# A weight piece's bias column: copied by ScalarE beside the upper halves, in place of GpSimd

## The chip, the cores and the metric

The kernel runs on one core of one Trainium2 chip. The metric is the device time of one execution in microseconds (us): the median of three runs, and beside it one execution taken by the hardware profiler. The engines are called by the profile's names: PE (TensorE, matmuls; PEld are its weight loads), DVE (VectorE), ACT (ScalarE), POOL (GpSimd), SP (SyncE, here the issuer of most transfers). L1458 is line 1458 of the kernel before.

## The reference

Four layers run over 4 x 1024 tokens of width 512: an attention over 64 context keys per batch, a mixture MLP, a second attention, and a normalising last layer. The change touches the MLP alone:

```python
xf = layernorm(x).reshape(-1, D)                       # 4096 x 512
top1 = argmax(softmax(xf @ gate_w.T))                  # one of 2 experts
masked = xf[None] * one_hot(top1).T[:, :, None]
h = relu(einsum('end,edh->enh', masked, w1) + b1[:, None, :])        # 512 -> 2048
routed = (einsum('enh,ehd->end', h, w2) + b2[:, None, :]).sum(axis=0)
shared = relu(xf @ sw1 + sb1) @ sw2 + sb2
x = x + tanh(g_ffn[0]) * (routed + shared)
```

`w1` with `b1`, and `sw1` with `sb1`, are the weights and biases of the hidden layers. A masked-out token still gives `relu(b1)` in the other expert; the kernel adds that as one row per expert.

## The kernel before, in words

The hidden layer of 2048 is cut into 16 pieces of 128 rows. A piece of one weight set is staged as 128 x 1025 float32: 512 columns for the way up, 512 for the way down, and one last column, the bias of these 128 hidden rows. Each piece is used in two halves, an upper half in a rounded format and a lower half that is the rest, so that three matmuls (`product3`, L117 to L119) stand for one exact product. ACT makes the upper half from the staged piece (`split_hi`, L1463 in `ml_w[:, 0]`) and counts `w_split`; POOL waits for `w_split` and makes the lower half (L1459), and counts `w_ready`. Ahead of the lower half POOL copies the bias column into column j of the small tile `b1` (L1458; tile `ml_b` in the profile).

For a piece j of a tile of tokens, PE does `up` (12 matmuls into `hid_bank`), ACT does the relu twice (L1622, bias `b1[:, j]`), DVE takes the difference as the lower half of the hidden values (`hidden_lo`, L1467), and PE does `down`. PE's order is up(j+1), down(j).

The tiles run in this order: tiles 0 to 6 with the shared weights, which are split once, in tile 0, and stay; then routed tiles, each with the weights of one expert, streamed anew piece by piece through four staging slots; the last of these is the half tile (`HALF_TILE`), which has 256 tokens and so half the matmul work for a whole set of weights; then the late tile (`LATE`) with the shared weights again, whose pieces are streamed a second time. Splits run 3 pieces ahead in tile 0 and 8 pieces ahead (`FAR_AHEAD`) in streamed tiles, so in the second half of a tile the pieces of the next tile are split. The late tile's pieces 0, 1, 2, 3 lie in the slots called w_96, w_97, w_98 and w_105 below; the half tile's pieces 8 to 15 in w_104 to w_111.

All orders are written out by hand, one program per engine; every engine works strictly in its order. A staging slot is loaded again by SP when POOL has finished the piece four places earlier (`w_ready`), and ACT waits for that transfer. SP in the late tile:

```python
for j in range(CH):
    sp.wait_ge(w_ready, chunk(s, j - RING, True))
    sp.dma_start(stage[:, j % RING, 0:WCOL], w_all[0][j]).then_inc(routed_in[j % RING], 16)
    if j == 1:
        residual_loads(HALF_TILE, half["rows"], half["expert"])
```

`residual_loads` brings the token list `ml_res_list` of the half tile, which POOL needs for its gathers (L1499); behind them POOL computes `rstd` of the late tile (L1512, L1514), on which DVE's `ml_shift` (L1655) and ACT's normalisation (L1583) wait. In the half tile POOL also scatters the rows of the tile before (L1505, L1506), one of the four scatters behind each of the first four splits. At the end of the half tile ACT turns the transposed rows into `xt` (L1590), DVE makes their lower halves (L1679), and PE's second pair of transposes (L1823) waits for that. DVE's L1796 adds the fallback row to the half tile's residual.

Of the kernel before, what the change touches and what calls it, by code (L numbers as in the profile page):

```python
# [10 lines left out]
ALU = mybir.AluOpType  # L11
ACT = mybir.ActivationFunctionType
# [3 lines left out]
BATCH, SEQ, D = 4, 1024, 512  # L16
# [10 lines left out]
WCOL = 2 * D + 1  # L27
# [23 lines left out]
class Core:  # L51
# [23 lines left out]
    def at(self, name, shape, place, dt=F32):  # L75
        return self.nc.alloc_sbuf_tensor_at(name, shape, dt, offset=self.base + place)

    def small(self, name, shape, dt=F32):
        place = self.end
        self.end += -(-4 * math.prod(shape[1:]) // 32) * 32  # L80
        return self.at(name, shape, place, dt)
# [1115 lines left out]
def mlp(core, x1, x1s, x2, w_all, gate_w, bias_rows, order, experts, starts, fallback):  # L1197
# [4 lines left out]
    ident, minus_half, eps, zero, gate = core.ident, core.minus_half, core.eps, core.zero, core.gate  # L1202
# [14 lines left out]
    stage = at("ml_stage", [P, RING, 1032], STAGE_AT)  # L1217
# [4 lines left out]
    w_hl = [at(f"ml_w{j}", [P, 2, 2 * D], SLOTS[j], F32R) for j in range(CH)]  # L1222
# [11 lines left out]
    b1 = small("ml_b1", [P, CH])  # L1234
# [38 lines left out]
    def tiles_loop(eng, body):  # L1273

        body(0, FIRST)
        with eng.Fori(1, NS - 2) as s:
            body(s, FIRST)
        body(NS - 2, FIRST)
        body(NS - 1, FIRST)
        body(NS, ROUTED)  # L1280
        with eng.Fori(NS + 1, HALF_TILE - 1) as s:
            body(s, ROUTED)
        body(HALF_TILE - 1, ROUTED)
        body(HALF_TILE, ROUTED)
        body(LATE, LATER)

    def is_at(s, t):
        return isinstance(s, int) and s == t

    def groups(t):  # L1290

        return HALF // P if is_at(t, HALF_TILE) else SUB
# [4 lines left out]
    def next_norm(s, kind):  # L1297

        return s + 1 if kind is FIRST and not is_at(s, NS - 2) and not is_at(s, NS - 1) else s + 2
# [6 lines left out]
    def chunk(s, j, streamed):  # L1306

        return CH * (s - NS + 1) + j + 1 if streamed else j + 1

    def weights(s, j):  # L1310
        return w_hl[LATE_SLOT[j] if is_at(s, LATE) else j]
# [8 lines left out]
    def slot(j, streamed):  # L1320

        return j % RING if streamed or j < RING else j % 2
# [131 lines left out]
    def split_lo(pool, s, j, streamed):  # L1454
        ring = slot(j, streamed)
        w = weights(s, j)
        pool.wait_ge(w_split, chunk(s, j, streamed))
        pool.tensor_tensor(b1[:, j:j + 1], stage[:, ring, 2 * D:WCOL], zero[:, 0:1], ALU.add)  # L1458
        pool.tensor_tensor(w[:, 1], stage[:, ring, 0:2 * D], w[:, 0].bitcast(F32),  # L1459
                           ALU.subtract).then_inc(w_ready, 1)  # L1460

    def split_hi(act, w, ring):
        act.activation(w[:, 0], stage[:, ring, 0:2 * D], ACT.Copy).then_inc(w_split, 1)  # L1463

    def hidden_lo(dve, s, j, n):
# [9 lines left out]

    def first_split_hi(act, j):
        act.wait_ge(shared_in[j], 16)
        split_hi(act, w_hl[j], j)

    def first_split_lo(pool, j):  # L1480
        split_lo(pool, 0, j, False)
# [11 lines left out]
    def gpsimd(pool, a1):  # L1493
# [22 lines left out]
        def split(s, j, streamed):  # L1516
            split_lo(pool, s, j, streamed)
# [61 lines left out]
    def scalar(act, a0, a1):  # L1579
        def norm(n, t):  # L1580
            act.wait_ge(norm_ready, n)
            for i in range(groups(t)):
                act.activation(x[:, i], x[:, i], ACT.Identity, bias=shift[:, i:i + 1],  # L1583
                               scale=rstd[:, i:i + 1]).then_inc(normed_x, 1)

        def turn_halves(t):
            for k in range(KC):
                act.wait_ge(turn_full, KC * (t - 1) + k + 1)
                n = groups(t) * P
                act.activation(xt[:, 0, k, 0:n], turn_bank[k % 2][:, 0:n], ACT.Copy).then_inc(turn_hi, 1)  # L1590

        def split(s, j, streamed):
            if streamed:
                ring = j % RING
                act.wait_ge(routed_in[ring], 16 * (CH // RING * (s - NS) + j // RING + 1))
                act.wait_ge(piece_done, CH * (s - 1) + (LATE_SLOT[j] if is_at(s, LATE) else j) + 1)
            else:
                ring = slot(j, False)
                act.wait_ge(shared_in[ring], 16 if j < RING else 16 * ((j - RING) // 2 + 2))
                if j == 11:  # L1600
                    act.wait_ge(a0.full, a0.ALL_USES)
                if j == 13:
                    act.wait_ge(a0.stored, a0.ALL_STORED)
            split_hi(act, weights(s, j), ring)

        for j in range(EARLY, AHEAD):
            split(0, j, False)

        def body(s, kind):
            n = groups(s) * P  # L1610
            streamed, more = kind is not FIRST, kind is not LATER
            to_streamed = more and (streamed or is_at(s, NS - 1))
            for j in range(CH):
                if is_at(s, NS - 2) and j == 4:
                    norm(EXTRA, NS)
                if more and j == (13 if is_at(s, NS - 1) else 11):
                    norm(next_norm(s, kind), s + 1)
                act.wait_ge(hid_full, CH * s + j + 1)
                if not (isinstance(s, int) and CH * s + j < 2):
                    act.wait_ge(piece_done, CH * s + j - 1)  # L1620
                for dst in (h_hl[:, j % 2, 0, 0:n], hid_bank[j % 2][:, 0:n]):
                    last = act.activation(dst, hid_bank[j % 2][:, 0:n], ACT.Relu, bias=b1[:, j:j + 1])  # L1622
                last.then_inc(hid_hi, 1)
                if is_at(s, 0) and j + AHEAD < CH:
                    split(s, j + AHEAD, False)
                if streamed and j + FAR_AHEAD < CH:
                    split(s, j + FAR_AHEAD, True)
                if to_streamed and j + FAR_AHEAD >= CH:
                    split(s + 1, j + FAR_AHEAD - CH, True)
                if kind is LATER:  # L1630
                    a1.early_scalar(act, j)
            if more:
                turn_halves(s + 1)
        tiles_loop(act, body)
# [180 lines left out]
    def tensor(pe, a0, a1):  # L1815
# [52 lines left out]
        def body(s, kind):  # L1868
# [3 lines left out]
            for j in range(CH):  # L1872
# [18 lines left out]

    return Mlp(sync=sync, gpsimd=gpsimd, scalar=scalar, vector=vector, tensor=tensor, first_loads=first_loads,
               first_split_hi=first_split_hi, first_split_lo=first_split_lo, first_hidden_lo=first_hidden_lo,
               first_up=first_up, late_store=late_store, out_ready=out_ready, ALL_OUT=groups_before(LATE) + SUB,
               w_ready=w_ready, piece_done=piece_done, turn_full=turn_full, turned_x=KC * LATE,
# [99 lines left out]
```

## Time and profile before

| | us |
|---|---|
| median of 3 runs (2175.09 to 2175.25) | 2175.2 |
| the profiled execution, its own time | 2174.33 |
| its span, first to last instruction | 2172.2 |
| PE busy | 2130.4 |
| DVE, ACT, POOL busy | 1024.8, 918.1, 938.5 |
| DMA, mean over the span | 106 GB/s |

The mean granted clock of TensorE is 0.995 of full speed. A busy share is an average over stages with different limits, so a stage is read by itself: which wait ends last there.

### The profile page before, as it was taken

To read this page: it belongs to the slowest core of one execution; us is meant where nothing else is said; L and a number is where in the kernel's file an instruction comes from. 1 tells how busy PE (TensorE), PEld (TensorE's weight loads), DVE (VectorE), ACT (ScalarE), POOL (GpSimd) and SP (SyncE) were. 2 spreads that over 40 slices of the span, in tenths; PEclk is the share of its full clock that TensorE was granted. 3 is DMA by queue.
4 is the path that set the end of the run, shared out by engine and by line. 5 is a ranking of instruction groups with operands and counts; after the bars stand their busy time and mean duration, and the time that the engine had idled before them with its cause. 6 is when DMAs were issued, how large, how long until landed. Compare 5 with 4: busy or idle time off the path is not lost.

```text
span 2172.2 us, 28876 instructions
## 1 busy us (share of the span) xinstructions
PE 2130.4 (98%) x10334; PEld 1784.4 (82%) x10334; DVE 1024.8 (47%) x1716; ACT 918.1 (42%) x1366; POOL 938.5 (43%) x812
## 2 busy tenths in 40 slices
PE   8999999999999999999999999999999999999996
PEld 7888888888888888888888888888888788788884
DVE  7888885423233244332222222212222245889887
ACT  5444544422223232244444444444444653355452
POOL 3322144300000022246566575675655841368685
PEclk9999999999999999999999999999999999999998
DMA  7132234212020123434344343453443761322312
GB/s 249 48 98 93 70 143 146 81 65 78 0 77 29 48 78 40 117 117 141 112 146 150 106 151 106 149 151 110 146 123 115 215 208 38 112 64 64 126 44 78
DMA packets 116094, 229.64 MB, mean 106 GB/s; under 512 B 36872, under 2 KB 37913, under 8 KB 115740
## 3 DMA queue, kind: packets, MB, share of 16 engines
q1 hardware_dynamic: 106828, 201.79, 30.4%
q0 software_dynamic: 9184, 26.76, 3.6%
q8 instruction: 51, 0.84, 0.2%
q14 instruction: 31, 0.25, 0.0%
HBM read 187.59 MB, written 40.93 MB: 105 GB/s over the span
## 4 chain that ended last, share of the span: by engine, by line
PE 86%; DVE 5%; POOL 4%; issue 3%; ACT 1%; DMA 1%; SPq 0%; POOLq 0%; DVEq 0%; ACTq 0%
PE bank L117 15%; PE bank L119 15%; PE bank L118 15%; PE pair L117 12%; PE pair L119 12%; PE pair L118 12%; PE bank L1158 2%; PE pair L1823 1%; POOL ml_w L1459 1%; DVE a_mass L808 1%; PE bank L1019 1%; POOL a_prob L469 1%; DVE a_top L801 1%; DVE a_res L862 0%; POOL a_normed L507 0%
## 5 line engine op out<-in xcount | busy, mean ns | idle before, releaser
L1467 DVE TENSOR_TENSOR ml_h<-pair,ml_h 128x512 fp32r<-128x512 f32 (+1 forms) x272 | 183.5, 675 | 918.7 <-ACT pair L1622 918.4
L1622 ACT ACTIVATE ml_h<-pair,ml_b 128x512 fp32r<-128x512 f32 (+1 forms) x272 | 184.0, 677 | 837.1 <-PE pair L119 832.8
L1459 POOL TENSOR_TENSOR ml_w<-ml_stage,ml_w 128x1024 fp32r<-128x1024 f32 x176 | 422.8, 2402 | 0.0
L117 PE MATMUL bank<-ml_w,ml_h 128*128 128x512 f32 x1056 | 415.0, 393 | 3.2 <-DVE ml_h L1467 3.2
L117 PE MATMUL pair<-xt,ml_w 128*128 128x512 f32 (+1 forms) x1088 | 416.6, 383 | 0.1
L119 PE MATMUL pair<-xt,ml_w 128*128 128x512 f32 (+1 forms) x1088 | 416.5, 383 | 0.0
L118 PE MATMUL pair<-xt,ml_w 128*128 128x512 f32 (+1 forms) x1088 | 416.5, 383 | 0.0
L118 PE MATMUL bank<-ml_w,ml_h 128*128 128x512 f32 x1056 | 411.2, 389 | 0.0
L119 PE MATMUL bank<-ml_w,ml_h 128*128 128x512 f32 x1056 | 411.1, 389 | 0.0
L117 PEld LDWEIGHTS pair<-xt,ml_w 128*128 128x128 f32 x1088 | 204.4, 188 | 40.8 <-POOL ml_w L1459 0.5
L118 PEld LDWEIGHTS pair<-xt,ml_w 128*128 128x128 f32 x1088 | 204.4, 188 | 40.2
L119 PEld LDWEIGHTS pair<-xt,ml_w 128*128 128x128 f32 x1088 | 204.4, 188 | 40.0
L117 PEld LDWEIGHTS bank<-ml_w,ml_h 128*128 128x128 f32 x1056 | 198.3, 188 | 43.7 <-DVE ml_h L1467 3.8
L119 PEld LDWEIGHTS bank<-ml_w,ml_h 128*128 128x128 f32 x1056 | 198.2, 188 | 41.6
L118 PEld LDWEIGHTS bank<-ml_w,ml_h 128*128 128x128 f32 x1056 | 198.4, 188 | 39.6 <-issue 0.2
L469 POOL TENSOR_TENSOR a_prob<-a_prob,a_inv 128x1024 f32<-128x1024 f32 x64 | 121.5, 1906 | 238.0 <-DVE a_inv L812 238.0
L1463 ACT ACTIVATE ml_w<-ml_stage 128x1024 fp32r<-128x1024 f32 x176 | 186.4, 1059 | 24.2 <-DMA ml_stage<-w_all 24.2
L1458 POOL TENSOR_TENSOR ml_b<-ml_stage,zero 128x1 f32<-128x1 f32 x176 | 49.7, 282 | 334.9 <-ACT ml_w L1463 334.3
L1512 POOL TENSOR_TENSOR ml_rstd<-ml_mean_var,eps 128x4 f32<-128x4 f32 x17 | 3.4, 200 | 396.6 <-DVE ml_mean_var L1650 396.6
L1622 ACT ACTIVATE pair<-pair,ml_b 128x512 f32<-128x512 f32 (+1 forms) x272 | 174.0, 640 | 0.0
L117 PE MATMUL bank<-a_wo,a_heads_t 128*128 128x512 f32 x256 | 104.7, 409 | 2.2 <-DVE a_heads_t L824 2.2
L118 PE MATMUL bank<-a_wo,a_heads_t 128*128 128x512 f32 x256 | 100.8, 394 | 0.0
(207 smaller groups left out, 3330.2 us busy)
## 6 DMA issues: line engine op xcount, KB each, us to landing
ml_stage<-w_all SPq DMA_DIRECT2D x176, 512.5 KB, 3.6
x_tiles<-x SPq DMA_DIRECT2D x23, 1024.0 KB, 7.2
a_res<-x SPq DMA_DIRECT2D x16, 1024.0 KB, 7.8
ml_other<-w_all SPq DMA_DIRECT2D x32, 256.5 KB, 6.0
ml_res<-x SPq DMA_DIRECT2D x8, 1024.0 KB, 5.7
x<-a_res SPq DMA_DIRECT2D x7, 1024.0 KB, 4.4
x1s<-ml_res SPq DMA_DIRECT2D x7, 1024.0 KB, 4.3
out<-a_res SPq DMA_DIRECT2D x7, 1024.0 KB, 4.5
```

Of the source, the lines that this page charges most:

```text
L117: pe.matmul(out, w[0], x[1], start=start, stop=False)
L118: pe.matmul(out, w[0], x[0], start=False, stop=False)
L119: return pe.matmul(out, w[1], x[0], start=False, stop=stop)
L469: pool.tensor_tensor(prob[:, par, i], prob[:, par, i], inv[:, i, :].unsqueeze(2).to_broadcast([P, HEADS, KEYS]), ALU.mult).then_inc(prob_r ...
L801: dve.tensor_reduce(top[:, i, :], raw, AX.X, ALU.max).then_inc(maxed, 1)
L808: dve.tensor_reduce(mass[:, i, :], prob[:, par, i], AX.X, ALU.add).then_inc(summed, 1)
L1158: mm = pe.transpose(bank[k % 4][:, i * P:(i + 1) * P], prob[:, s.par, i, 2 * a:2 * a + 2, :].rearrange("p h s -> p (h s)"), ident[:, :])
L1458: pool.tensor_tensor(b1[:, j:j + 1], stage[:, ring, 2 * D:WCOL], zero[:, 0:1], ALU.add)
L1459: pool.tensor_tensor(w[:, 1], stage[:, ring, 0:2 * D], w[:, 0].bitcast(F32), ALU.subtract).then_inc(w_ready, 1)
L1463: act.activation(w[:, 0], stage[:, ring, 0:2 * D], ACT.Copy).then_inc(w_split, 1)
L1467: dve.tensor_tensor(h_hl[:, j % 2, 1, 0:n], hid_bank[j % 2][:, 0:n], h_hl[:, j % 2, 0, 0:n].bitcast(F32), ALU.subtract).then_inc(hid_ready, 1)
L1622: last = act.activation(dst, hid_bank[j % 2][:, 0:n], ACT.Relu, bias=b1[:, j:j + 1])
```

## The change

The bias copy moves from POOL's `split_lo` to ACT's `split_hi`, ahead of the upper half. On ACT it is a Copy activation of 128 x 1. Each engine's waits stay as they were, at the head of its pair: ACT's waits for the transfer and for the weight slot now stand ahead of the bias copy, POOL's wait for `w_split` stands ahead of the lower half.

```diff
         pool.wait_ge(w_split, chunk(s, j, streamed))
-        pool.tensor_tensor(b1[:, j:j + 1], stage[:, ring, 2 * D:WCOL], zero[:, 0:1], ALU.add)
         pool.tensor_tensor(w[:, 1], stage[:, ring, 0:2 * D], w[:, 0].bitcast(F32),
                            ALU.subtract).then_inc(w_ready, 1)
 
-    def split_hi(act, w, ring):
+    def split_hi(act, w, j, ring):
+        act.activation(b1[:, j:j + 1], stage[:, ring, 2 * D:WCOL], ACT.Copy)
         act.activation(w[:, 0], stage[:, ring, 0:2 * D], ACT.Copy).then_inc(w_split, 1)
@@
-        split_hi(act, w_hl[j], j)
+        split_hi(act, w_hl[j], j, j)
@@
-            split_hi(act, weights(s, j), ring)
+            split_hi(act, weights(s, j), j, ring)
```

Two places show what moves. On ACT, at the start of the half tile: `xt` are the turned rows, the two L1622 are the two relus of a piece, L1463 is the upper half of piece w_104 (piece 8 of the half tile).

```order
 L1590 ACTIVATE xt<-pair 128x256 x4
 L1622 ACTIVATE ml_h<-pair,ml_b_121 128x256
 L1622 ACTIVATE pair<-pair,ml_b_121 128x256
+L1462 ACTIVATE ml_b_121<-ml_stage 128x1
 L1463 ACTIVATE ml_w_104<-ml_stage 128x1024
```

The bias copy (L1462 in the changed kernel) comes between the relu and the upper half, and so it does before every L1463 of the program.

On POOL, in the middle of the half tile, behind the gathers of the residual (L1499 stands ahead of these rows): L1512 and L1514 are `rstd` of the late tile, the pairs behind it are the lower halves of w_111 and of the late tile's pieces 0 and 1. Before:

```order
 L1512 TENSOR_TENSOR ml_rstd<-ml_mean_var,eps 128x4
 L1514 TENSOR_TENSOR ml_rstd<-ml_rstd,minus_half 128x4
 L1458 TENSOR_TENSOR ml_b_121<-ml_stage,zero 128x1
 L1459 TENSOR_TENSOR ml_w_111<-ml_stage,ml_w_111 128x1024
```

And in the changed kernel (where L1458 is the lower half):

```order
 L1512 TENSOR_TENSOR ml_rstd<-ml_mean_var,eps 128x4
 L1514 TENSOR_TENSOR ml_rstd<-ml_rstd,minus_half 128x4
 L1458 TENSOR_TENSOR ml_w_111<-ml_stage,ml_w_111 128x1024
 L1458 TENSOR_TENSOR ml_w_96<-ml_stage,ml_w_96 128x1024
 L1458 TENSOR_TENSOR ml_w_97<-ml_stage,ml_w_97 128x1024
```

POOL now goes from one lower half to the next with nothing between; the number and order of the lower halves, scatters and gathers are as before.

## Rows read from the trace of the kernel before

**Rows 1.** The page: span, and busy time of each engine (share of the span) xinstructions.

```profile
span 2172.2 us, 28876 instructions
PE 2130.4 (98%) x10334; PEld 1784.4 (82%) x10334; DVE 1024.8 (47%) x1716; ACT 918.1 (42%) x1366; POOL 938.5 (43%) x812
```

**Rows 2.** Windows: us, busy PE, PEld, DVE, ACT, POOL, then clock, DMA share, GB/s.

```profile
345.00:1676.00 1331.00, 1331.00 (x5980) 1101.03 (x5980) 385.26 (x729) 513.91 (x746) 540.51 (x499) 1.00 0.35 104
1676.00:1731.00 55.00, 49.97 (x313) 44.24 (x312) 17.40 (x36) 33.51 (x56) 46.81 (x44) 1.00 0.63 190
```

**Rows 3.** Timeline of PE, half tile: start, duration, instruction, [idle before it <-releaser].

```profile
1711.06 0.50 PE L117 MATMUL bank<-ml_w,ml_h 128*128 128x512 f32 x1 [1.59 <-DVE ml_h L1467]
1714.84 0.50 PE L117 MATMUL bank<-ml_w,ml_h 128*128 128x512 f32 x1 [0.69 <-DVE ml_h L1467]
1718.83 0.50 PE L117 MATMUL bank<-ml_w,ml_h 128*128 128x512 f32 x1 [0.93 <-DVE ml_h L1467]
1728.86 1.25 PE L1823 MATMUL pair<-ident,x_tiles 128*128 128x128 f32 x8 [1.82 <-DVE xt L1679]
```

**Rows 4.** Timeline of POOL, half tile.

```profile
1681.55 0.19 POOL L1458 TENSOR_TENSOR ml_b<-ml_stage,zero 128x1 f32<-128x1 f32 x1 [5.05 <-ACT ml_w L1463]
1681.69 2.41 POOL L1459 TENSOR_TENSOR ml_w<-ml_stage,ml_w 128x1024 fp32r<-128x1024 f32 x1
...
1697.14 0.20 POOL L1458 TENSOR_TENSOR ml_b<-ml_stage,zero 128x1 f32<-128x1 f32 x1
1697.28 2.40 POOL L1459 TENSOR_TENSOR ml_w<-ml_stage,ml_w 128x1024 fp32r<-128x1024 f32 x1
1699.64 0.18 POOL L1458 TENSOR_TENSOR ml_b<-ml_stage,zero 128x1 f32<-128x1 f32 x1
...
1709.42 1.05 POOL L1514 TENSOR_TENSOR ml_rstd<-ml_rstd,minus_half 128x4 f32<-128x4 f32 x1
1710.46 0.18 POOL L1458 TENSOR_TENSOR ml_b<-ml_stage,zero 128x1 f32<-128x1 f32 x1
...
1720.43 0.18 POOL L1458 TENSOR_TENSOR ml_b<-ml_stage,zero 128x1 f32<-128x1 f32 x1
1720.58 2.39 POOL L1459 TENSOR_TENSOR ml_w<-ml_stage,ml_w 128x1024 fp32r<-128x1024 f32 x1
1722.94 1.18 POOL L1458 TENSOR_TENSOR ml_b<-ml_stage,zero 128x1 f32<-128x1 f32 x1
```

**Rows 5.** The chain that ended last, in order of time, half tile: start, us, what.

```profile
1680.50 0.98 ACT ml_w L1463
...
1702.73 3.29 DMA ml_res_list<-order
...
1722.99 3.52 DMA ml_stage<-w_all
1726.53 1.06 ACT ml_w L1463
```

**Rows 6.** Timeline of ACT at three places: attention 0, a routed tile, the half tile.

```profile
35.76 0.20 ACT L729 ACTIVATE gate<-gate_in 128x4 f32<-128x4 f32 x1
35.86 1.91 ACT L622 ACTIVATE a_wo<-a_wo_raw 128x2048 fp32r<-128x2048 f32 x1
...
1660.79 0.69 ACT L1622 ACTIVATE ml_h<-pair,ml_b 128x512 fp32r<-128x512 f32 x1 [3.23 <-PE pair L119]
...
1716.56 1.06 ACT L1463 ACTIVATE ml_w<-ml_stage 128x1024 fp32r<-128x1024 f32 x1 [2.24 <-DMA ml_stage<-w_all]
```

**Rows 7.** Timeline of DVE, half tile.

```profile
1710.51 0.16 DVE L1655 SCALAR_TENSOR_TENSOR ml_shift<-ml_mean_var,ml_rstd 128x4 f32<-128x4 f32 x1 [4.93 <-POOL ml_rstd L1514]
1710.59 0.42 DVE L1467 TENSOR_TENSOR ml_h<-pair,ml_h 128x256 fp32r<-128x256 f32 x1
...
1721.29 2.78 DVE L1796 TENSOR_TENSOR ml_res<-ml_res,ml_fall 128x1024 f32<-128x1024 f32 x1
```

**Rows 8.** All bias copies on POOL: duration ns min/median/max, first and last start.

```profile
L1458 POOL TENSOR_TENSOR ml_b<-ml_stage,zero x176: 179/189/1916, 312.6 to 1776.7; 128x1 f32<-128x1 f32 x176
```

**Rows 9.** Windows, L1458 alone: us, POOL busy (instructions), clock, DMA share, GB/s.

```profile
1676.00:1731.00 55.00, 3.81 (x15) 1.00 0.63 190
```

## The prediction

> **What bounds the kernel now.** The page comes first: PE is busy for 2130.4 of 2172.2 us [rows 1], so a change on other engines can only give back part of the 42 us in which PE waits, or add to them. Next, the windows by stage. From tile 0 of the MLP to the last full routed tile (345 to 1676 us) PE is busy in all 1331 us [rows 2], while ACT has 514 and POOL 541 us of work. Most of the 176 moved copies lie there, on both engines beside a full PE. The half tile with what follows it (1676 to 1731 us) is another case: PE has 49.97 of 55 us and POOL 46.81 [rows 2]; half the matmuls meet a whole set of weights. The timeline of PE shows where the 5.03 us go, in four waits of 1.59, 0.69, 0.93 and 1.82 us [rows 3]; I read each back to its cause.
>
> The chain of waits runs there through POOL, from the upper half of w_104 on ACT to the turned rows at 1728.86 [rows 4, 5]. POOL stands idle 5.05 us, gets w_104 at 1681.55, and from then on has no pause but one for a list. The first PE wait ends with DVE's L1467 at 1710.59, which had stood behind ml_shift, and that had waited 4.93 us for POOL's rstd [rows 7]. The second follows from the same rstd by ACT's normalisation. The third is a relu behind an upper half that waited 2.24 us for its transfer at 1716.56 [rows 6], and that transfer had waited for POOL to finish w_111 (piece 15) in the same slot. The fourth stands behind the last upper half on ACT, 1726.53, whose transfer set out at 1722.99, when POOL had finished piece 3 of the late tile [rows 5]. All four come sooner if POOL comes sooner.
>
> **What the change takes from POOL.** A bias copy lasts 0.18 to 0.20 us here, but what follows starts 0.14 us after its start: 1681.55 to 1681.69, 1697.14 to 1697.28, 1720.43 to 1720.58 [rows 4]. A lower half starts the next instruction 2.36 us after its own start (1697.28 to 1699.64). So a pair takes 2.50 us now and a lower half alone 2.36, if two lower halves overlap at their seam as a lower half and a copy do. I take 0.14 us per copy; the bounds are 0.10 (the seam is worse by 0.04) and 0.19 (the median copy, [rows 8], no overlap lost).
>
> How many of them are on the chain: of the 15 copies between 1676 and 1731 us [rows 9], six (w_104 to w_109, first at 1681.55, last at 1699.64 [rows 4]) lie ahead of the list. SP issues the list behind the transfer that waits for w_109, so it sets out earlier by the six. It takes 3.29 us [rows 5], and the copy of w_110 lies beside it and gives nothing. Then come rstd (1709.42) and five more copies, w_111 and late pieces 0 to 3, from 1710.46 to 1720.43. Three later ones are behind the release at 1722.99. Eleven on the chain: 11 x 0.14 = 1.54 us.
>
> **What it puts on ACT.** The trace of before has no 128x1 activation. The nearest is the 128x4 one at 35.76 us: 0.20 us long, the next one starts 0.10 us after it [rows 6]. I take a = 0.10 us per copy; the bounds are 0.05 and 0.20 (no overlap). It counts on the chain only where POOL or the turned rows wait for ACT: w_104 at 1680.50 and the last upper half at 1726.53 [rows 5], 2 x 0.10 = 0.20 us. Elsewhere POOL is behind ACT: the upper half that starts at 1716.56 (late piece 3) ends by 1717.62 and POOL takes that piece at 1720.43 [rows 4, 6], 2.8 us later, so 0.10 more, less the 1.2 us by which POOL gets faster, still fits. In the full routed tiles ACT waits 3.23 us for PE per piece [rows 6]: 0.10 us is hidden there. If that cover were gone, the 160 copies behind tile 0 (176 [rows 8] less 16) would cost 16 us. A relu behind an upper half that waits for a transfer starts 0.10 us later; in this stretch that is a part of the terms below, and in tile 0 the relu has PE's whole up and down of other pieces as cover, which a full PE at 345 to 1676 us shows [rows 2].
>
> The number of transfers and their queue do not change. SP's order is the same; its waits for w_ready end earlier.
>
> **Sum.** First and second PE wait: 6 x 0.14 - 0.10 = 0.74 us earlier. Third: w_111's copy more and one more a, 0.74 + 0.14 - 0.10 = 0.78. Fourth, which ends last: 1.54 - 0.20 = 1.34 us earlier. PE can take it: the work before the fourth wait ends 0.78 us earlier, so that wait shrinks by 1.34 - 0.78 = 0.56 to 1.26 us and does not vanish. What is late next is the same turning, 1.26 us of it; behind it PE is full. From bounds: 11 x 0.10 - 2 x 0.20 = 0.70 to 11 x 0.19 - 2 x 0.05 = 1.99 us. The profiled execution had 2174.33 us beside its span of 2172.2, and the median of runs is 0.87 above it; the gain is taken off each alike: span 2170.9, profiled 2173.0, median 2175.2 - 1.3 = 2173.9 us, by bounds 2173.2 to 2174.5.
>
> **A rule weighed.** One bias copy, at 1722.94, lasted 1.18 us; DVE's L1796, two inputs from SBUF, had started at 1721.29 and lasted 2.78, to 1724.07 [rows 4, 7]. It looks as if L1796 had waited for the lower half that ended at 1722.94, and then held POOL back for 1.13 us. The Trainium skill (SBUF — State Buffer, "SBUF: two separate sides") says that GpSimd and such a VectorE instruction share one pair of ports, held by whoever starts first for a whole instruction, and that ScalarE never waits there. The trace agrees, with 1.18 us in place of 0.18. By this rule a copy on ACT is safe from such waits, but POOL is not: the next lower half meets the wait. The eleven copies of the sum were not hit, so no term changes; what it could do otherwise is the third rival.
>
> **Rivals.**
>
> 1. The gain is swallowed: something other than POOL paces the half tile. For it: DMA share 0.63 there against 0.35 before [rows 2], and ACT waits for transfers. Against it: at 1720.43 POOL takes a piece whose upper half ended 2.8 us ago, so transfers could be later by that much. The time would be 2175.2, with the two a 2175.4 us.
>
> 2. Slower: the copy is dear on ACT. With a price a, the chain moves by 2a - 1.54, so the turn is at a = 0.77 us, four times the longest bound. ACT has 33.51 of 55 us of work there [rows 2] and 16 splits, so it is full at a = 21.49 / 16 = 1.34. At a copy of 1.18 us (POOL's slow one) it would be 2175.2 + 0.82 = 2176.0 us; slower by 0.2% needs some 1.54 us. Against it: 0.20 us for four columns.
>
> 3. The port comes in the way. If L1796 starts ahead of late piece 3 on POOL, and not behind it, the chain loses 1.13 us: 2173.9 + 1.1 = 2175.0. Against it: L1796 starts 0.71 us after that piece now (1721.29 to 1720.58); in the changed kernel the piece moves by 0.74 + 5 x 0.14 = 1.44 us and L1796, which hangs on the transfer released by late piece 0, by about 0.9, so the margin grows to some 1.2 us.
>
> 4. More than forecast: PE's 5.03 us of waits all go, 2170.2 us, if POOL's earlier start also lets the transfers fall better. No row asks for it.
>
> **How the numbers follow.** Forecast 0.70, swallowed 0.15, dear 0.05, port 0.06, more 0.04. The range takes the forecast's bounds, 2173.2 to 2174.5, and reaches up over the first and third rival, 2175.0 to 2175.4, and a little down towards the fourth: 2172.9 to 2175.5 us. What a measurement of this kernel can tell from no change is 0.2%, 4.35 us: nearly every case is inside. Faster by more needs the whole of rival 4 (0.02), slower by more a copy of 1.54 us or a collision in the full tiles (0.02); the rest, 0.96, is within.
>
> **What would show it.** Right: the copy on ACT lasts some 0.2 us with the next start 0.1 after; POOL's lower halves in the half tile follow at 2.36 us; the waits of PE in rows 3 shrink, the list sets out 0.7 us earlier against the start of the half tile; 345 to 1676 us keeps a full PE. Wrong: lower halves at 2.50 us (the seam), POOL waiting for ACT behind 1685 us, a long lower half beside L1796 ahead of 1722, or a PE wait in a full tile.

## The result, and the profile after

The changed kernel takes 2182.92 us (median of 7 runs, 2179.14 to 2184.96) against 2175.2 us of the kernel before on the same chip (7 runs, 2172.69 to 2175.97). The ratio is 1.0032, 95% interval 1.0023 to 1.0041: slower by 0.3%, some 7 us. The forecast was 2173.9 us with a range of 2172.9 to 2175.5, so it missed in size and in sign. The profiled execution took 2183.3 us with a span of 2181.2, 9.0 us more than the span of before [rows 1].

The page's first rows after the change: span, and busy time of each engine.

```profile
span 2181.2 us, 28876 instructions
PE 2134.0 (98%) x10334; PEld 1787.2 (82%) x10334; DVE 1038.2 (48%) x1716; ACT 935.3 (43%) x1542; POOL 911.5 (42%) x636
```

POOL lost its 176 copies and 27 us of busy time, ACT gained 17. DVE, which the change does not touch, is busy for 13.4 us more with the same 1716 instructions. The prediction's sum has no term for DVE, and this is the row to start from. Most of the 13.4 us went into two instructions of the half tile, the second and the fifth row here. DVE there, to be read against [rows 7]; the first row is from the full tile before it:

```profile
1648.24 2.28 DVE L1796 TENSOR_TENSOR ml_res<-ml_res,ml_fall 128x2048 f32<-128x2048 f32 x1
...
1711.76 2.31 DVE L1655 SCALAR_TENSOR_TENSOR ml_shift<-ml_mean_var,ml_rstd 128x4 f32<-128x4 f32 x1 [4.26 <-POOL ml_rstd L1514]
1713.99 0.41 DVE L1467 TENSOR_TENSOR ml_h<-pair,ml_h 128x256 fp32r<-128x256 f32 x1
...
1722.64 0.43 DVE L1467 TENSOR_TENSOR ml_h<-pair,ml_h 128x256 fp32r<-128x256 f32 x1 [2.39 <-ACT pair L1622]
1722.98 10.89 DVE L1796 TENSOR_TENSOR ml_res<-ml_res,ml_fall 128x1024 f32<-128x1024 f32 x1
1733.80 0.74 DVE L1467 TENSOR_TENSOR ml_h<-pair,ml_h 128x256 fp32r<-128x256 f32 x2
```

L1655 takes 2.31 us in place of 0.16 and L1796 takes 10.89 in place of 2.78. Behind L1796 two pieces of hidden values (L1467) wait until 1733.80. Two more places got longer near 922 and 940 us in the first routed tile (L1699 3.47 us for 1.27, L1655 3.28 for 1.15), but beside a PE that is busy in all of 868 to 960 us, so they cost nothing that shows. POOL beside the half tile's DVE, to be read against [rows 4]; the last two rows are lower halves of the same run, asked for in narrower windows:

```profile
1648.75 4.05 POOL L1458 TENSOR_TENSOR ml_w<-ml_stage,ml_w 128x1024 fp32r<-128x1024 f32 x1 [1.77 <-ACT ml_w L1463]
...
1710.67 1.05 POOL L1514 TENSOR_TENSOR ml_rstd<-ml_rstd,minus_half 128x4 f32<-128x4 f32 x1
1711.71 21.07 POOL L1458 TENSOR_TENSOR ml_w<-ml_stage,ml_w 128x1024 fp32r<-128x1024 f32 x9
...
1711.71 4.65 POOL L1458 TENSOR_TENSOR ml_w<-ml_stage,ml_w 128x1024 fp32r<-128x1024 f32 x2
...
1716.34 2.39 POOL L1458 TENSOR_TENSOR ml_w<-ml_stage,ml_w 128x1024 fp32r<-128x1024 f32 x1
```

Nine lower halves now run without a break from 1711.71 to 1732.78 (1711.71 + 21.07). They start 2.34 us apart (the run less its last 2.33, over eight), each a few hundredths before the one ahead of it has ended: the first two end at 1716.36, the third starts at 1716.34. The boundary between one instruction of POOL and the next is called a seam here, a bare seam where lower half follows on lower half. L1655 ends at the first bare seam, 1714.07. L1796 ends at 1733.87, 1.09 us after the whole run. About 1.1 us is what it needs when nothing is in its way (1.21 in e5 below); for the 9.8 us ahead of that it made no progress that shows. L1467, which reads `pair` from PSUM and only its other input from SBUF, goes through the same run of POOL in its usual 0.41 to 0.43 us, so the run does not slow all that DVE does. In a full tile, where POOL pauses between pieces, the same two lines meet the other way round: L1796 starts first, takes its usual 2.28 us for twice the columns, and the lower half beside it takes 4.05 (the first row of each fence).

PE's waits in the half tile, to be read against [rows 3]:

```profile
1714.45 0.79 PE L117 MATMUL bank<-ml_w,ml_h 128*128 128x512 f32 x1 [3.00 <-DVE ml_h L1467]
1715.05 0.63 PE L118 MATMUL bank<-ml_w,ml_h 128*128 128x512 f32 x1
1715.47 0.63 PE L119 MATMUL bank<-ml_w,ml_h 128*128 128x512 f32 x1
...
1734.26 0.80 PE L117 MATMUL bank<-ml_w,ml_h 128*128 128x512 f32 x1 [5.99 <-DVE ml_h L1467]
...
1739.30 0.39 PE L118 MATMUL bank<-ml_w,ml_h 128*128 128x512 f32 x1
1739.53 0.40 PE L119 MATMUL bank<-ml_w,ml_h 128*128 128x512 f32 x1
...
1740.15 0.47 PE L117 MATMUL pair<-xt,ml_w 128*128 128x512 f32 x1 [0.22 <-DVE xt L1679]
```

The waits add up to 9.21 us, against 5.03. And the six matmuls behind each of the two long waits start some 0.43 us apart (0.42 from 1715.05 to 1715.47), where they start 0.23 apart elsewhere (1739.30 to 1739.53). The windows show why; columns as in [rows 2], the clock ahead of the last two numbers:

```profile
345.00:1676.00 1331.00, 1330.09 (x5971) 1099.90 (x5970) 387.93 (x725) 527.01 (x891) 516.62 (x351) 1.00 0.35 104
1676.00:1731.00 55.00, 49.27 (x304) 43.76 (x302) 22.96 (x33) 35.05 (x74) 46.43 (x30) 0.97 0.64 196
...
1714.40:1718.40 4.00, 3.95 (x15) 3.37 (x16) 0.42 (x1) 4.00 (x8) 4.00 (x2) 0.61 0.66 177
...
1734.20:1739.00 4.80, 4.74 (x17) 3.99 (x18) 1.82 (x5) 0.92 (x2) 0.00 (x0) 0.60 0.75 261
```

After each long wait PE runs at the lower of its two levels for 3 to 4 us (a granted clock of 0.61 and 0.60 as the mean of a window that is part at each). Twelve matmuls at 0.43 in place of 0.23 us cost some 12 x 0.20 = 2.4 us. Before, all of 1676 to 1731 us had a clock of 1.00.

**Where the 9.0 us are.** The chain of waits gives the start of the turn of the last full tile and of attention 1 behind the late tile: 1582.51 to 1783.97 us before, 1584.33 to 1792.50 after, so 201.46 and 208.17. This stretch took 6.7 us more: 4.2 of waits (9.21 - 5.03) and some 2.4 of slow matmuls. Of the other 2.3, 0.5 lie behind it, and 1.82 had gathered ahead of it. 1.2 of these are there by 868 us, most of it one PE wait of 0.89 us at 841 us behind a transfer of `x_tiles` (14.2 us). This wait comes and goes between executions of the kernels below: e3, with no copy on ACT, has 0.33 us of it, the kernel before none, and e8 and e11, with the copy, none. Some 0.6 are the full routed tiles, by this part of the chain:

```profile
1495.12 0.88 PE pair L1823 x8
1498.73 1.25 PE pair L1823 x8
1584.33 0.87 PE pair L1823 x8
1587.94 1.25 PE pair L1823 x8
```

The tile's period is 89.21 us (1495.12 to 1584.33); before it was 89.14 (1493.37 to 1582.51), and the second turn took 1.16 us for its 1.25. ACT makes `xt` for it behind an upper half, and now behind the bias copy too:

```profile
1585.52 0.20 ACT L1462 ACTIVATE ml_b<-ml_stage 128x1 f32<-128x1 f32 x1
1585.61 1.06 ACT L1463 ACTIVATE ml_w<-ml_stage 128x1024 fp32r<-128x1024 f32 x1
1586.56 1.08 ACT L1590 ACTIVATE xt<-pair 128x512 fp32r<-128x512 f32 x2
```

The copy costs ACT 0.09 us from start to start, as estimated. That leaves two theories for the 6.7 us. **Seam** (the port theory of the expectations below): POOL's copies were gaps between its lower halves, in which DVE's instructions with two inputs from SBUF got in; without them these wait, L1796 to the end of POOL's run. **ACT**: the copy on ACT delays the upper halves and relus, and DVE's long instructions are only bystanders.

### The profile page after: what moved, and what is told of

Read it like the earlier page. It is cut to its first block, busy times and chain, and to the rows that moved or that the text cites. A ratio compares the mean times of both kernels' runs of the same rounds, so it can differ in the third digit from the quotient of the medians.

```text
span 2181.2 us, 28876 instructions
## 1 busy us (share of the span) xinstructions
PE 2134.0 (98%) x10334; PEld 1787.2 (82%) x10334; DVE 1038.2 (48%) x1716; ACT 935.3 (43%) x1542; POOL 911.5 (42%) x636
## 4 chain that ended last, share of the span: by engine, by line
PE 85%; DVE 6%; POOL 4%; issue 3%; DMA 1%; ACT 1%; SPq 0%; POOLq 0%; DVEq 0%; ACTq 0%
PE bank L117 15%; PE bank L119 15%; PE bank L118 15%; PE pair L117 12%; PE pair L119 12%; PE pair L118 12%; PE bank L1158 2%; PE pair L1823 1%; POOL a_prob L469 1%; PE bank L1019 1%; DVE a_mass L808 1%; POOL ml_w L1458 1%; DMA x_tiles<-x 1%; POOL a_normed L507 1%; POOL a_normed L510 1%
## 5 line engine op out<-in xcount | busy, mean ns | idle before, releaser
L1467 DVE TENSOR_TENSOR ml_h<-pair,ml_h 128x512 fp32r<-128x512 f32 (+1 forms) x272 | 183.5, 675 | 909.0 <-ACT pair L1622 907.6
L1458 POOL TENSOR_TENSOR ml_w<-ml_stage,ml_w 128x1024 fp32r<-128x1024 f32 x176 | 435.8, 2481 | 369.1 <-ACT ml_w L1463 368.4
L1622 ACT ACTIVATE ml_h<-pair,ml_b 128x512 fp32r<-128x512 f32 (+1 forms) x272 | 184.2, 677 | 825.7 <-PE pair L119 821.5
L1463 ACT ACTIVATE ml_w<-ml_stage 128x1024 fp32r<-128x1024 f32 x176 | 186.1, 1058 | 0.0
L1622 ACT ACTIVATE pair<-pair,ml_b 128x512 f32<-128x512 f32 (+1 forms) x272 | 174.4, 641 | 0.0
L1512 POOL TENSOR_TENSOR ml_rstd<-ml_mean_var,eps 128x4 f32<-128x4 f32 x17 | 3.4, 201 | 398.3 <-DVE ml_mean_var L1650 398.3
L117 PE MATMUL bank<-a_wo,a_heads_t 128*128 128x512 f32 x256 | 104.9, 410 | 2.4 <-DVE a_heads_t L824 2.4
L119 PE MATMUL bank<-a_wo,a_heads_t 128*128 128x512 f32 x256 | 100.6, 393 | 0.0
L118 PE MATMUL bank<-a_wo,a_heads_t 128*128 128x512 f32 x256 | 100.6, 393 | 0.0
```

The lines of the kernel that those rows point to most:

```text
L117: pe.matmul(out, w[0], x[1], start=start, stop=False)
L118: pe.matmul(out, w[0], x[0], start=False, stop=False)
L119: return pe.matmul(out, w[1], x[0], start=False, stop=stop)
L1467: dve.tensor_tensor(h_hl[:, j % 2, 1, 0:n], hid_bank[j % 2][:, 0:n], h_hl[:, j % 2, 0, 0:n].bitcast(F32), ALU.subtract).then_inc(hid_ready, 1)
```

## The experiments

Every ratio is to the kernel before, run beside it. The "stretch" is the one above, from the last full tile's turn to attention 1, in one profiled execution: 201.5 us before, 208.2 in the changed kernel. `gap` is a small tile that nobody reads.

| | median us | ratio, 95% interval | L1655, L1796 us | stretch us |
|---|---|---|---|---|
| e1, gap ahead of all | 2176.05 | 1.0003 [0.9994, 1.0013] | 0.16, 2.88 | 202.0 |
| e2, before + ACT's copy | 2176.38 | 1.0004 [0.9994, 1.0014] | 0.16, 2.83 | 202.8 |
| e3, copy nowhere | 2181.52 | 1.0027 [1.0017, 1.0037] | 2.31, 11.31 | 207.4 |
| e4, gap ahead of nine | 2175.48 | 1.0003 [0.9993, 1.0013] | 0.16, 2.84 | 201.1 |
| e5, late L1796 | 2176.66 | 1.0005 [0.9996, 1.0013] | 2.31, 1.21 | 202.9 |
| e6, late L1796, one gap | 2174.39 | 0.9997 [0.9988, 1.0006] | 0.16, 1.22 | 202.8 |
| e9, short memset | 2181.75 | 1.0022 [1.0011, 1.0033] | 2.34, 11.02 | 208.6 |
| e10, POOL waits for itself | 2175.46 | 0.9999 [0.9991, 1.0008] | 2.31, 2.17 | 201.6 |
| e8, one gap | 2173.89 | 1.0002 [0.9993, 1.0011] | 2.31, 3.83 | 201.6 |
| e11, long memset | 2175.16 | 1.0005 [0.9996, 1.0014] | 2.31, 1.44 | 201.4 |
| e12, one-input copy | 2175.66 | 1.0004 [0.9995, 1.0013] | 0.16, 2.66 | 203.7 |
| e7, before, late L1796 | 2174.73 | 1.0001 [0.9992, 1.0010] | 0.16, 1.80 | 202.5 |

The kernel before had medians of 2174.85, 2175.14 and 2174.7 us beside e1 to e4, the next four and the last four, with single runs from 2172.7 to 2178.5 and one of 2185.4: differences of 1 us between kernels are not told apart here, and a stretch, being one execution, differs by as much (201.1 to 203.7 us in the runs that are as quick as before).

**e1_gap_all**: the changed kernel with an idle copy on POOL where the bias copy was.

```diff
         pool.wait_ge(w_split, chunk(s, j, streamed))
+        pool.tensor_tensor(gap[:, j:j + 1], stage[:, ring, 2 * D:WCOL], zero[:, 0:1], ALU.add)
         pool.tensor_tensor(w[:, 1], stage[:, ring, 0:2 * D], w[:, 0].bitcast(F32),
```

> The changed kernel, and POOL still copies the bias column ahead of each lower half, into a tile that nobody reads; ACT's copy stays. Port theory (the lower halves of POOL, back to back, keep DVE's instructions with two SBUF inputs out until POOL's run ends): the short copy lets DVE in again, L1796 lasts 2 to 3 us in place of 10.9 and L1655 0.2 in place of 2.3; time 2176 to 2177, which is before plus some 1 to 2 us of ACT's copy. ACT theory (the copy on ACT delays the relus and turned rows): as slow as the changed kernel or slower, 2182 to 2185.

**e2_act_copy_more**: the kernel before, in which ACT makes a second, idle copy.

```diff
-    def split_hi(act, w, ring):
+    def split_hi(act, w, j, ring):
+        act.activation(gap[:, j:j + 1], stage[:, ring, 2 * D:WCOL], ACT.Copy)
```

> The kernel before, and ACT copies the bias column a second time, into a tile that nobody reads, at the place where the changed kernel copies it. Port theory: 2176 to 2177, with L1796 of the half tile at 2 to 3 us; what ACT's copy costs by itself is some 0.09 us per turning of rows, 9 times, and 0.1 to 0.2 in the half tile. ACT theory: 2181 to 2184.

**e3_no_copy**: the kernel before without POOL's bias copies and with none on ACT. It leaves the hidden layer's bias out: `b1` is set to zero once.

```diff
-        pool.tensor_tensor(b1[:, j:j + 1], stage[:, ring, 2 * D:WCOL], zero[:, 0:1], ALU.add)
```

> The kernel before with the bias copies taken out of POOL and put nowhere (b1 is zero, so the relus leave the bias out). Port theory: L1796 of the half tile lasts 8 to 11 us, and the time is that of the changed kernel less ACT's part, 2180 to 2182. ACT theory: nothing is on ACT, so 2173 to 2175, what the prediction had forecast or a little better.

**e4_gap_run**: e1's idle copy, ahead only of the nine lower halves of the run (piece 15 of the half tile, pieces 0 to 7 of the late tile).

```diff
+        if is_at(s, LATE) and j < 8 or is_at(s, HALF_TILE) and j == 15:
+            pool.tensor_tensor(gap[:, j:j + 1], stage[:, ring, 2 * D:WCOL], zero[:, 0:1], ALU.add)
```

> The changed kernel with the idle copy on POOL ahead of 9 lower halves only, the run behind rstd in the half tile (piece 15 and the late tile's pieces 0 to 7). Port theory: L1655 and L1796 are short again, 2175 to 2177, at or below the kernel with all 176 idle copies. ACT theory: 2182 to 2185. If the loss sits in other stages too (0.9 us of PE waits appeared at 779 to 868 us), it comes out between, at 2177 to 2179.

These four tell the theories apart. With no copy on ACT, taking the copies from POOL costs 0.27% (e3). With the copy on ACT and POOL's in place there is no difference that can be told (e2). Doing the change and giving POOL back its gaps is no different from before (e1), and nine gaps of 176 do it (e4). The timeline of DVE and POOL in e3 shows the changed kernel's two long instructions beside the same run:

```profile
1710.49 2.31 DVE L1656 SCALAR_TENSOR_TENSOR ml_shift<-ml_mean_var,ml_rstd 128x4 f32<-128x4 f32 x1 [3.93 <-POOL ml_rstd L1515]
...
1721.28 11.31 DVE L1797 TENSOR_TENSOR ml_res<-ml_res,ml_fall 128x1024 f32<-128x1024 f32 x1
...
1710.44 21.06 POOL L1458 TENSOR_TENSOR ml_w<-ml_stage,ml_w 128x1024 fp32r<-128x1024 f32 x9
```

In e2 the tile's period is 89.20 us (1494.22 to 1583.42) and in e3 89.15: ACT's copy is those hundredths per tile; nothing more of the loss can be put down to it, though e2's interval leaves room for up to 0.14%.

**e5_late_add**: the changed kernel with L1796 of the half tile moved behind the lower halves of the turned rows (`turn_los`), where nothing that PE needs stands behind it. **e6_late_add_gap1**: e5 with one idle copy on POOL, behind `rstd` and ahead of piece 15, for L1655.

```diff
-                if kind is ROUTED and j == (13 if is_at(s, HALF_TILE) else 10):
+                if kind is ROUTED and j == 10 and not is_at(s, HALF_TILE):
+                    fall_add(s)
...
             if more:
                 turn_los(s + 1)
+            if is_at(s, HALF_TILE):
+                fall_add(s)
```

> The changed kernel, with DVE's addition of the fallback row (L1796) of the half tile moved behind the lower halves of the turned rows, where POOL's run is over or nearly over; nothing on POOL. Port theory: the relu halves of DVE no longer stand behind that addition; L1655 still waits one lower half, 2.3 us; time 2176 to 2178, some 5 to 6 us under the changed kernel. If waits of other instructions make the loss, it stays at 2181 to 2184.

> As the run before (late addition), and one idle 128x1 copy on POOL, behind rstd and ahead of piece 15's lower half. Port theory: L1655 takes 0.2 us again, and the forecast's gain on POOL is there at last: 2174 to 2175.5, 1.5 to 2.5 us under the run with the late addition alone. If one idle copy doesn't let L1655 in, it equals that run.

Moving the one addition takes back most of the loss (1.0005 against 1.0032). L1655 still takes 2.31 us, and the first PE wait is 4.45 us in e5's execution, in which POOL also waited 3.08 us for the list (1.63 in the changed kernel). With the gap of e6 L1655 takes 0.16 us and the first wait is 1.11 us, but the gain does not show: the stretch is 202.9 us in e5 and 202.8 in e6, and the intervals of the two ratios overlap. So the loss hangs on L1796 and what is queued behind it; that L1655 adds to it is not shown, and e8, e10 and e11 below speak against it.

**e9_gap_memset**: the nine gaps of e4 as a 128x1 memset, which reads nothing. **e10_self_wait**: no instruction in the gap, but a wait of POOL for its own lower half before.

```diff
+        if is_at(s, LATE) and j < 8 or is_at(s, HALF_TILE) and j == 15:
+            pool.memset(gap[:, j:j + 1], 0.0)                           # e9
+            pool.wait_ge(w_ready, chunk(s, j, streamed) - 1)            # e10
```

> The changed kernel with an idle 128x1 memset (it reads nothing) on POOL ahead of the 9 lower halves behind rstd in the half tile. If any short instruction between two lower halves lets DVE in: as with the idle copy, 2175 to 2177 and L1796 at 2 to 3 us. If DVE gets in only because the copy itself reads two inputs and has to take the port anew: 2181 to 2184, L1796 near 10 us.

> The changed kernel, and ahead of the same 9 lower halves POOL waits on w_ready until its own lower half before is done; no instruction is added that works on data. If the next lower half holds the port because it is begun before the one ahead of it has ended, this wait makes a seam and DVE gets in: L1796 at 2 to 4 us, 2175 to 2177. If a seam on POOL is not enough and a short instruction is needed: 2181 to 2184.

e9 is slower than before by 0.2%, within noise as slow as the change. Its POOL, and DVE's addition:

```profile
1723.25 0.09 POOL L1460 MEMSET ml_gap<- 128x1 f32 x1
1723.30 2.39 POOL L1461 TENSOR_TENSOR ml_w<-ml_stage,ml_w 128x1024 fp32r<-128x1024 f32 x1
...
1722.82 11.02 DVE L1799 TENSOR_TENSOR ml_res<-ml_res,ml_fall 128x1024 f32<-128x1024 f32 x1
```

A gap of 0.05 us, from the memset's start to that of the lower half (1723.25 to 1723.30), does not let DVE in, at any of the four seams that the addition meets in this execution. In e10 there is no copy at all, the lower halves start some 2.5 us apart in place of 2.34, each some 0.14 us after the one ahead has ended (1714.48 against 1712.01 + 2.33), and L1796 gets in at the first seam that it meets, in front of a lower half that then takes 3.20:

```profile
1724.65 3.20 POOL L1460 TENSOR_TENSOR ml_w<-ml_stage,ml_w 128x1024 fp32r<-128x1024 f32 x1
...
1723.42 2.17 DVE L1798 TENSOR_TENSOR ml_res<-ml_res,ml_fall 128x1024 f32<-128x1024 f32 x1
```

That left two readings of e9: the gap is too short, or a memset is the wrong kind of instruction. **e11_gap_memset96** has a longer memset ahead of the late tile's pieces 4 to 7, **e12_gap_one_input** a copy of one input in e4's nine places, and **e8_gap_one** a single idle copy ahead of piece 5.

```diff
+        if is_at(s, LATE) and 4 <= j < 8:                               # e11
+            pool.memset(gap[:, j - 4], 0.0)                             # 128 x 96
+        if is_at(s, LATE) and j < 8 or is_at(s, HALF_TILE) and j == 15: # e12
+            pool.tensor_copy(gap[:, j:j + 1], stage[:, ring, 2 * D:WCOL])
+        if is_at(s, LATE) and j == 5:                                   # e8
+            pool.tensor_tensor(gap[:, j:j + 1], stage[:, ring, 2 * D:WCOL], zero[:, 0:1], ALU.add)
```

> The changed kernel with an idle 128x96 memset on POOL, which reads nothing, ahead of the lower halves of the late tile's pieces 4 to 7, the four seams that L1796 passed. The 128x1 memset left 0.05 us between starts and DVE stayed out; by the longest memsets in these traces (128x64 0.145 us, 128x128 0.206 us) this one lasts some 0.17 us and leaves about 0.13, as the idle copy did (0.14). If the length of the seam lets DVE in, L1796 lasts 2 to 4 us and the kernel is at 2175 to 2177 us. If it is the kind of instruction (one that reads two inputs), L1796 lasts 10.9 us or more and the kernel is at 2181 to 2183 us.

> The changed kernel with an idle copy of one input (128x1) on POOL ahead of the nine lower halves of the run. If two inputs are what lets DVE in, this one acts like the memset: L1655 2.3 us, L1796 about 11 us, the kernel at 2181 to 2183 us. If any instruction that reads, or any seam of some 0.1 us, does, L1655 lasts 0.16 us, L1796 2 to 3 us, and the kernel is at 2175 to 2177 us.

> The changed kernel with one idle 128x1 copy on POOL, only ahead of the lower half of the late tile's piece 5, which is the second seam behind the start of L1796 there (1722.98 us in the changed kernel; seams at about 1723.4, 1725.7, 1728.1, 1730.4). If one such seam is enough, L1796 gets in there: it lasts some 4 us (to the seam at 1725.7 and 1.1 of its own) in place of 10.89, and the kernel is at 2175 to 2177 us. If DVE needs a row of seams, or if what keeps it out is something else in POOL's run, it lasts 10.9 us and the kernel is at 2181 to 2183 us.

All three are back at the level of before. e11, POOL and DVE:

```profile
1723.12 0.17 POOL L1460 MEMSET ml_gap<- 128x96 f32 x1
1723.26 3.26 POOL L1461 TENSOR_TENSOR ml_w<-ml_stage,ml_w 128x1024 fp32r<-128x1024 f32 x1
...
1722.81 1.44 DVE L1799 TENSOR_TENSOR ml_res<-ml_res,ml_fall 128x1024 f32<-128x1024 f32 x1
```

The memset leaves 0.14 us between the starts, and L1796 is in at once: it ends at 1724.25, 1.13 us after the memset's start, and the lower half behind it takes 0.9 longer. e12's one-input copy (0.17 us, 0.14 between starts) does the same. So, of what was tried, it is the length of the gap that decides and not the kind of instruction. e8 shows how little it takes:

```profile
1709.49 14.12 POOL L1461 TENSOR_TENSOR ml_w<-ml_stage,ml_w 128x1024 fp32r<-128x1024 f32 x6
1723.58 1.19 POOL L1460 TENSOR_TENSOR ml_gap<-ml_stage,zero 128x1 f32<-128x1 f32 x1
1724.72 7.10 POOL L1461 TENSOR_TENSOR ml_w<-ml_stage,ml_w 128x1024 fp32r<-128x1024 f32 x3
...
1720.89 3.83 DVE L1799 TENSOR_TENSOR ml_res<-ml_res,ml_fall 128x1024 f32<-128x1024 f32 x1
```

L1796 waits past the bare seam inside POOL's x6 and gets in at the one seam with a copy; the idle copy is then the one that waits (1.19 us). One copy of 0.14 us takes back the whole difference, as far as can be told (1.0002, interval up to 1.0011). L1655 has no gap in e8 and takes 2.31 us, and PE's first wait is as long as in the changed kernel. Behind it only one other wait is left, the last, at half of the 1.82 us that it had before [rows 3]:

```profile
1712.23 0.50 PE L117 MATMUL bank<-ml_w,ml_h 128*128 128x512 f32 x1 [3.08 <-DVE ml_h L1470]
...
1728.48 1.25 PE L1826 MATMUL pair<-ident,x_tiles 128*128 128x128 f32 x8 [0.92 <-DVE xt L1682]
```

The clock falls behind the first wait there too (0.69 from 1712.2 to 1716.2), and yet the stretch is 201.6 us against 201.5 before: what L1655 costs at the first wait comes back at the later ones. e10 and e11 are alike, with first waits of 3.05 and 2.85 us. What L1796 costs does not come back.

**e7_before_late_add**: the kernel before with e5's late addition.

> The kernel before, with its copies on POOL, and L1796 of the half tile moved behind the lower halves of the turned rows, where it stands free. In the kernel before L1796 held POOL back by 1.0 us (the copy of 1.18 us). If that was on the chain to the last waits of the half tile, this is faster by up to 1.0 us, 2174.2 against 2175.2; if the late transfers have room, no difference. Either way it is inside what can be told apart: ratio 0.999 to 1.001.

No difference that can be told. No kernel here beats the one before: the lowest ratio, e6 at 0.9997, has 1 inside its interval. The changed kernel with both e8's copy and e6's was not tried.

## Why the prediction was wrong

**The step that failed** is in "A rule weighed": "the next lower half meets the wait. The eleven copies of the sum were not hit, so no term changes". It took a seam between two lower halves to be as good for DVE as one between a lower half and a copy, so that without the copy only the loser's name would change, and the sum has no term for a DVE that waits. The runs show otherwise: at the bare seam L1796 does not get in (e3, four seams passed, 11.31 us), at a seam with 0.14 us of something else it does (e4, e8, e11, e12). In the kernel before that something was the copy at 1722.94 that lasted 1.18 us [rows 4]. The prediction read this row as a cost of the copy; it was the place where DVE was let through. In the changed kernel L1796 lasts 8.1 us longer, PE waits 5.99 us for the hidden values queued behind it, and the stretch takes 6.7 us more where 1.3 less was forecast.

The Trainium skill (SBUF — State Buffer, "SBUF: two separate sides") says that the shared pair goes to whoever starts first, for the whole instruction. The runs agree that the loser stands still, on either engine: 10.89 us on DVE, 4.05 on POOL. By that rule alone, L1796, which started at 1722.98, would have been ahead of the lower half behind the next seam (at some 1723.4) and, by an estimate from its 1.1 to 1.2 us, have ended some 1.6 us after its start; it was passed by that one and three more, and here the measurement decides. The Trainium skill's further condition in that section, that GpSimd instructions which only write don't contend, fits e11, where the memset lasts its 0.17 us while the addition runs, and the copies of e4, e8 and e12, which read, last 1.17 to 1.19 us in its place; e9 shows that this does not help when the memset is short.

**What the change takes from POOL**: the size per copy was right (2.34 us from lower half to lower half, forecast 2.36), and so was its first effect: the list sets out 119.6 us behind the last full tile's turn (1703.93 - 1584.33) in place of 120.2, 0.6 earlier where 0.74 was forecast. In e4, where six of the eleven copies are gone and DVE is let in, the first PE wait is 0.75 us in place of 1.59, by 0.84 shorter where 0.74 was forecast, and the last one is 2.10 in place of 1.82; the stretch is 0.35 us shorter (one execution). So this part of the forecast gain is there, and a third of it goes again in the last wait; it is too small to be seen in the times.

**What it puts on ACT**: 0.20 us, the next start 0.09 behind, as forecast. That it is hidden in the full routed tiles was wrong by a little: not by the 3.23 us wait per piece, but once per turn, where `xt` stands behind the upper half, 0.07 us per tile, some 0.6 over all.

**Rivals.** The third named the right resource and asked whether L1796 would start ahead of a lower half; it priced the meeting at 1.13 us on POOL and took the growing margin as safety. The margin did grow, from 0.71 to 1.91 us (1722.98 against 1721.07), and it was no safety: the price was on DVE, 8.1 us (10.89 - 2.78), for the reason that L1796 did come behind a lower half. The second, a dear copy on ACT, falls with e2. **What would show it** listed the seam between lower halves, and a long lower half, as things to be seen on POOL; no sign asked how DVE's instructions end there. The range was worked out from prices of the moved instruction, and none of its bounds held the loss of a gap.

## What to carry to other kernels

A tiny instruction between long ones can be the only place where another engine gets in, so before it is moved away ask who shares a resource with its neighbours and where their waits end. An instruction that lasts longer than elsewhere and ends where another engine's next one begins is such a guest. Where a long two-input addition on DVE must run beside a row of GpSimd instructions, put it where nothing is queued behind it, or leave one gap where it is due.

## What was not expected of the hardware

Lower halves of 128x1024 on GpSimd that follow one another with a few hundredths of a us of overlap keep a 128x1024 DVE addition waiting over four seams, 10.9 to 11.3 us; seams with 0.05 us between starts (a 128x1 memset) do too, one with 0.14 us, or one at which POOL waits for its own last lower half, does not. The seams tried leave the range from 0.05 to 0.14 us open. In the half tile L1655, with four columns, ended at the first bare seam each time (2.31 us in e3, e5 and e8). It does not always: behind two bare lower halves of the first routed tile, near 940 us, it ended at the seam between them in e3, e4, e6, e8, e9 and e10 (0.92 or 0.93 us) and passed it in the changed kernel, e5, e11 and e12 (3.28 us). So a bare seam can go either way for the same instruction, and what decides it is open; L1796 got in at none of the nine bare seams that it met in the changed kernel, e3 and e8. Also open is why e9's runs lie as far apart as 2173.5 and 2185.4 us: that DVE gets in by luck in some of them would fit and was not shown.

A wait of 3.00 us on PE was followed by some 3 us at the lower level of the clock, waits of 1.59 and 1.82 us in the kernel before by none. The length of the wait alone does not tell: one of 2.70 us in e3 was followed by a clock of 1.00 (1713.1 to 1717.1), one of 1.79 us in e12 by 0.62 (1732.8 to 1736.8). In the account of the changed kernel some 2.4 of the 6.7 us are slow matmuls. Half of them stand behind the first wait, which in e8 costs nothing in the end, and half behind the wait for L1796.
